# Edge sums of layers two and three in three PSUM banks

## The edit

In layers two and three the per-tile sums go round banks 5, 6 and 7, and each waits for the flush of the tile three before it instead of two. The transposes and the weight product of a window move from bank 7 to bank 4. The copy of the column numbers in bank 4 is gone; the comparison reads `iota` in SBUF, as layer one does. Layer one is unchanged. Two waits are added: before the first sum in bank 7 for the last bias of layer one, and before the first transpose in bank 4 for the last attribute copy.

```diff
--- before.py
+++ after.py
@@ -90,6 +90,14 @@
         def used_before(l, i):
 
             return l * ((NT + 1 - i % 2) // 2) + i // 2
+
+        def sum_bank(l, tile):
+
+            return bank[5 + tile % (2 if l == 0 else 3)]
+
+        def turn_bank(l):
+
+            return bank[7 if l == 0 else 4]
 
         def due(value):
 
@@ -805,7 +813,7 @@
                     act.wait_ge(S("flat_turned"), 2 * n + b + 1)
                     if n:
                         act.wait_ge(S("applied"), n)
-                    a.activation(turned[:, b * 512:(b + 1) * 512], bank[7], ACT.Copy).then_inc(S("turn_copied"), 1)
+                    a.activation(turned[:, b * 512:(b + 1) * 512], turn_bank(l), ACT.Copy).then_inc(S("turn_copied"), 1)
 
                 if l == 0:
                     for q in range(5):
@@ -1140,9 +1148,13 @@
                         tile = 4 * Q + k
                         if k % 2 == 0:
                             pe.wait_ge(S("msg_ready"), l * 2 * QB + 2 * Q + k // 2 + 1)
-                        if l or tile >= 2:
-                            pe.wait_ge(S("flushed_b"), l * TB + max(0, tile - 1))
-                        m.matmul(bank[5 + tile % 2][:, :AC], oneh[:, Q % 2, k, :], msg[:, Q % 2, k, :], start=True, stop=True)\
+                        if l:
+                            pe.wait_ge(S("flushed_b"), l * TB + max(0, tile - 2))
+                            if l == 1 and tile == 2:
+                                pe.wait_ge(S("biased"), NT)
+                        elif tile >= 2:
+                            pe.wait_ge(S("flushed_b"), tile - 1)
+                        m.matmul(sum_bank(l, tile)[:, :AC], oneh[:, Q % 2, k, :], msg[:, Q % 2, k, :], start=True, stop=True)\
                             .then_inc(S("summed"), 1)
                 if l == 0:
                     for q in range(4):
@@ -1156,13 +1168,15 @@
                         if n:
                             pe.wait_ge(S("turn_copied"), 2 * n)
                             pe.wait_ge(S("biased"), n)
+                        if n == NT:
+                            pe.wait_ge(S("attr_ready"), QB)
                     else:
                         pe.wait_ge(S("turn_copied"), 2 * n + 1)
                         pe.wait_ge(S(f"xw_loaded{i % 2}"), 16 * used_before(l, i) + 16)
                     for r in (2 * b, 2 * b + 1):
                         rows = flat[:, r, :] if r < R else xw[:, i % 2, :]
                         for c in range(2):
-                            last = m.transpose(bank[7][:, (2 * (r % 2) + c) * P:(2 * (r % 2) + c + 1) * P], rows[:, c * P:(c + 1) * P], ident)
+                            last = m.transpose(turn_bank(l)[:, (2 * (r % 2) + c) * P:(2 * (r % 2) + c + 1) * P], rows[:, c * P:(c + 1) * P], ident)
                     last.then_inc(S("flat_turned"), 1)
 
                 def apply(i):
@@ -1172,7 +1186,7 @@
                     if n == 0:
                         pe.wait_ge(S("layer_w_loaded"), 16 * 13)
                     for r in range(8):
-                        last = m.matmul(bank[7][:, :D], turned[:, r * P:(r + 1) * P], lw[:, l, r, :], start=(r == 0), stop=(r == 7))
+                        last = m.matmul(turn_bank(l)[:, :D], turned[:, r * P:(r + 1) * P], lw[:, l, r, :], start=(r == 0), stop=(r == 7))
                     last.then_inc(S("applied"), 1)
 
                 project(0)
@@ -1771,20 +1785,14 @@
             st.run(v.tensor_scalar(winB, winB, float(AC), None, ALU.mult))
             for l in range(LAYERS):
                 dve.wait_ge(S("acc_cleared"), NT + 1 + l * NT)
-                if l == 1:
-                    dve.wait_ge(S("attr_ready"), QB)
-                    st.run(v.tensor_copy(bank[4][:, :P], iota))
-
                 def flush_B(Q, k, wins):
-                    flush(Q, k, wins, bank[5 + k % 2], S("summed"), S("flushed_b"), l * TB)
-
-                column_numbers = bank[4][:, :P] if l else iota
+                    flush(Q, k, wins, sum_bank(l, 4 * Q + k), S("summed"), S("flushed_b"), l * TB)
 
                 def compare(Q):
 
                     h = Q % TURN
                     dve.wait_ge(S(f"fed{h}"), fed_before(l, h) + Q // TURN * 16 + 16)
-                    v.tensor_tensor(oneh[:, Q % 2, :, :], column_numbers.rearrange("p (a s) -> p a s", a=1).broadcast_to([P, 4, P]),
+                    v.tensor_tensor(oneh[:, Q % 2, :, :], iota.rearrange("p (a s) -> p a s", a=1).broadcast_to([P, 4, P]),
                                     rec[h][:, :, W_SEG:W_SEG + 1].broadcast_to([P, 4, P]), ALU.is_equal)\
                         .then_inc(S("seg_ready"), 1)
 
@@ -1813,7 +1821,7 @@
                     dve.wait_ge(S("applied"), n + 1)
                     if n:
                         dve.wait_ge(S("updated"), n)
-                    v.tensor_tensor(biased, bank[7][:, :D], vecs[:, l, :], ALU.add).then_inc(S("biased"), 1)
+                    v.tensor_tensor(biased, turn_bank(l)[:, :D], vecs[:, l, :], ALU.add).then_inc(S("biased"), 1)
                     dve.wait_ge(S("biased"), n + 1)
                     dve.wait_ge(S(f"xw_loaded{h}"), 16 * used_before(l, i) + 16)
                     if l < LAYERS - 1:
```

## The program it belongs to

```python
ew = edge_attr @ edge_w + edge_b
for l in range(3):
    residual = x
    msg = relu(x[src] * ew)
    out = zeros((n, D))
    for i in range(3):                      # relations
        h = segment_sum(msg * rel_masks[i][:, None], dst, num_segments=n)
        out = out + (h * inv_cnt[i][:, None]) @ weights[l, i]
    out = out + x @ roots[l] + biases[l]
    x = residual + relu(out)
```

## The kernel as it stood

| | |
|---|---|
| median of 3 runs | 8136.19 us (8126.48 to 8164.12) |
| profiled execution | 8155.21 us, span 8153.4 us |
| TensorE products, busy | 5213.0 us (64%) |
| VectorE busy | 4252.4 us (52%) |
| GpSimd busy | 4092.0 us (50%) |
| ScalarE busy | 2292.0 us (28%) |
| sums, 5136 half products (line 1145) | 1897.7 us, idle before them 1587.1 us |
| flushes, 2568 (line 1658) | 1081.1 us, idle before them 935.2 us |
| multiplications, 1284 (line 1799) | 826.3 us, idle before them 1164.1 us |
| gathers, 2568 (line 602) | 2455.6 us, idle before them 2305.7 us |
| granted TensorE clock, mean | 0.772 of full speed |

### One profiled run, no edit

How to read it: one execution, slowest core, us unless ns; L and a number is a source line. 1 busy time by engine, 2 the same in 40 slices (tenths; PEclk the granted TensorE clock), 3 DMA queues, 4 the chain that set the end, 5 groups by cost and what they waited for, 6 DMA issues and landing times.

```text
span 8153.4 us, 89353 instructions
## 1 busy us (share of the span) xinstructions
PE 5213.0 (64%) x24982; PEld 3189.4 (39%) x24982; DVE 4252.4 (52%) x9659; ACT 2292.0 (28%) x5880; POOL 4092.0 (50%) x4199
## 2 busy tenths in 40 slices
PE   5256666577778735666666665666666566666658
PEld 1133333255555523444444443333433333333335
DVE  6665555455555524355555554555555455555553
ACT  0034444344444411222222221222222122222221
POOL 2344444556565671255555555555555455555520
PEclk9577777677777857878777777888788777777779
DMA  3010000123222310233333333333333333333320
GB/s 111 15 30 17 17 17 15 41 80 82 81 78 78 82 36 16 90 98 101 101 100 98 99 93 95 103 103 105 102 107 105 86 99 102 97 100 102 99 67 16
DMA packets 444939, 624.91 MB, mean 77 GB/s; under 512 B 97034, under 2 KB 330196, under 8 KB 444499
## 3 DMA queue, kind: packets, MB, share of 16 engines
q0 software_dynamic: 187648, 457.52, 20.4%
q1 hardware_dynamic: 250100, 159.14, 6.8%
q10 hardware_dynamic: 6754, 2.96, 0.2%
HBM read 556.32 MB, written 62.94 MB: 76 GB/s over the span
## 4 chain that ended last, share of the span: by engine, by line
PE 29%; DVE 15%; issue 10%; another core or an unknown queue 10%; ACT 2%; DVEq 2%; DMA 0%; SPq 0%; POOL 0%; ACTq 0%; POOLq 0%
PE banks L1145 16%; DVE acc_mem L1658 6%; DVE z_mem L1799 5%; PE banks L1175 4%; PE banks L1133 3%; PE banks L1088 2%; PE banks L1078 2%; PE banks L1130 1%; ACT z_mem L787 1%; DVE z_mem L1787 1%; DVE acc_mem L1601 1%; PE banks L1165 1%; DVEq L1658 1%; PE banks L1021 0%
## 5 line engine op out<-in xcount | busy, mean ns | idle before, releaser
L602 POOL DMA_INDIRECT sort_mem<-x_d,x_mem x2568 | 2455.6, 956 | 2305.7 <-DVE z_mem L1799 1047.4
L1145 PE MATMUL banks<-z_mem 128*128 128x257 f32 x5136 | 1897.7, 503 | 1587.1 <-DVE acc_mem L1658 1143.1
L1145 PEld LDWEIGHTS banks<-z_mem 128*128 128x128 f32 x5136 | 1068.8, 239 | 2375.1 <-issue 1220.8
L1658 DVE TENSOR_TENSOR acc_mem<-acc_mem,banks 128x257 f32 x2568 | 1081.1, 421 | 935.2 <-PE banks L1145 494.7
L1799 DVE TENSOR_TENSOR z_mem<-banks,sort_mem 128x512 f32<-128x512 f32 x1284 | 826.3, 686 | 1164.1 <-remote 631.5
L787 ACT ACTIVATE z_mem<-z_mem 128x512 f32<-128x512 f32 x1284 | 768.4, 628 | 1959.2 <-DVE z_mem L1799 1436.9
L560 POOL DMA_INDIRECT recB_d<-acc_mem,sort_mem x740 | 741.1, 1002 | 907.3 <-DVE sort_mem L1390 691.2
L569 POOL DMA_INDIRECT acc_mem<-h_d,xnt_mem x808 | 829.4, 1027 | 532.2 <-PE banks L1021 315.1
L1021 PE MATMUL banks<-acc_mem,xnt_mem 128*128 128x257 f32 x1616 | 670.6, 532 | 393.5 <-issue 203.9
L979 PE MATMUL banks<-xnt_mem,acc_mem 125*128 125x512 f16 (+1 forms) x3200 | 676.0, 376 | 368.8 <-ACT acc_mem L661 275.3
L979 PEld LDWEIGHTS banks<-xnt_mem,acc_mem 125*128 125x128 f16 x3200 | 341.4, 108 | 681.9 <-DVE xnt_mem L1503 309.0
(11 more groups left out here) (342 smaller groups left out, 5557.2 us busy)
## 6 DMA issues: line engine op xcount, KB each, us to landing
x_mem<-recB_d SPq DMA_DIRECT2D x642, 68.0 KB
sort_mem<-x_d,x_mem POOLq DMA_INDIRECT x2568
x_mem<-at_d SPq DMA_DIRECT2D x428, 64.0 KB
at_d<-x_mem SPq DMA_DIRECT2D x214, 64.0 KB
acc_mem<-h_d,xnt_mem POOLq DMA_INDIRECT x808
x_mem<-x_d SPq DMA_DIRECT2D x100, 128.0 KB
acc_mem<-in_edge_attr SPq DMA_DIRECT2D x40, 312.5 KB
recB_d<-acc_mem,sort_mem POOLq DMA_INDIRECT x740
```

What stands on the lines that cost most here:

```text
L602: pool.indirect_dma_start(out=xg[h % XG][:, k, :], out_offset=None, in_=x_ds[l % 2], in_offset=bass.IndirectOffsetOnAxis(ap=reci[h][:, k, ...
L1145: m.matmul(bank[5 + tile % 2][:, :AC], oneh[:, Q % 2, k, :], msg[:, Q % 2, k, :], start=True, stop=True)\
L1658: v.tensor_tensor(a_, a_, bank_[:, :AC], ALU.add).then_inc(flushed, 1)
```

## Timing with the edit

New time over old: 1.0034, so close to no change.

The changed kernel takes 8178.37 us (median of 29 runs) against 8151.89 us for the kernel before in the same comparison: ratio 1.0034, 95% interval 1.0024 to 1.0044. Its profiled execution has a span of 8195.6 us.

What follows compares the result with a forecast made beforehand. The prediction took layers two and three as a ring of gather, multiply and sum with slack in each member. Of a bound near 280 us, some 125 would arrive, less 20 for the comparison: 8030 us, 7930 to 8130 in 8 of 10.

Steps and rivals of the forecast that it cites:

- 0.65 us per group of flush wait: Layers two and three: VectorE's idle time until TensorE has summed, 115.7 us over 179 groups; bound near 280 us over 428 groups.
- a bit under half: Share of the near 280 us bound expected to arrive, some 125 us; the wait for rows takes some back.
- 20 us would be paid for the SBUF comparison: Layers two and three: comparison reading SBUF costs VectorE 0.02 us and GpSimd 0.1 us per group, charged as 20 us.
- The link itself: Third and fourth products wait for flushes; with three banks only the fourth waits, so 0.5 to 0.9 us leaves.
- GpSimd idle 1.7 us per group for the multiplication: Layers two and three: GpSimd issues gathers about 5 us of a 6.7 us group, then idles until VectorE has multiplied.
- VectorE 1.1 us for what I took for gathered rows: Layers two and three: VectorE's wait for rows, 201.3 us over 179 groups, expected to take back some of the saving.
- the strongest way to the other side: GpSimd's issue and gather latency pace the stage; saving returns as row waits, comparison adds 0.1 us per group: 8180 us.
- No change to speak of (within 0.5%): Whole kernel: time within 0.5% of the kernel before, chance 0.19; faster by over 0.5% 0.72, slower 0.09.
- the 26 that the prediction had read from layer one: GpSimd's gathers took 975 ns in layer one, whose comparison reads SBUF, against 949 ns.

## Looking back

### Why the prediction was wrong

**What was forecast.** 8030 us against the 8136.19 known then, 1.3% faster: 0.65 us per group of flush wait would go, a bit under half of it would arrive, and 20 us would be paid for the SBUF comparison. Measured: 8178.37 us against 8151.89, ratio 1.0034 (1.0024 to 1.0044).

**The main cause.** Layers two and three move at the pace that GpSimd's bursts of gathers and the stalls with them set, 6.7 to 7.0 us per group, and not at that of the work of VectorE and TensorE. With two of the four gathers of each group left out, the kernel before fell from 8038.34 to 7194.96 us. In that state the third bank brought 156 us more (7038.91 us); with all gathers it brought nothing. In the changed kernel VectorE's wait before the flush fell by 188 us (309.5 to 121.9), and its wait before the multiplication that the profile calls remote rose by 230 us (478.2 to 707.9). The records of the signals between the engines show what that wait is: every one of the 120 before and 157 after ended with a signal of TensorE that came at least 1.5 us (3 us in the median before) after the recorded end of the product. With half the gathers such late signals were nearly gone (6 of 2209 recorded, against 466 of 1789).

**The link itself was right.** The prediction said that with a third bank a group's third product no longer waits for its first flush, and that 0.5 to 0.9 us of one product leaves there. So it is: after a stall the next multiplication comes 4.3 us later instead of 5.2, in the median. The size of the idle time was nearly right too: it put 0.65 us per group there, the two layers had 0.72 (309.5 us over 428 groups), and 188 us, or 0.44 us per group, went. But the gain doesn't stay. From one multiplication to the next, the quick groups of layer three (lower quartile) went from 5.2 to 4.3 us and the slow ones (upper quartile) from 8.6 to 9.4, with a mean of 7.0 us in both kernels.

**The step that failed is "I expect a bit under half", some 125 us that would arrive.** None did. I read the idle times of the engines as reserves of each: GpSimd idle 1.7 us per group for the multiplication, VectorE 1.1 us for what I took for gathered rows, and the sum of the flush waits as time that leaves the path. They are one cycle. In its commonest form it lasts 13.7 us for two groups: eight gathers issued back to back (9.9 us), some 1.7 us until VectorE multiplies, 1.3 us of multiplication and 0.8 us until GpSimd resumes. Flushes, products and projections run inside the 9.9 us and had time there already. Shortening them lets VectorE reach the same point earlier and stand there longer. The prediction named a pace set by GpSimd and the latency of its gathers as the strongest way to the other side and put it at 8180 us. That the kernel ended at 8178 is in part luck: the pace of the bursts holds, but the latency of the gathers and the price of the comparison, which made up the rest of that figure, do not. No change to speak of (within 0.5%), which is what came, had been given a chance of 0.19.

**A gather latency doesn't set the pace either.** With GpSimd allowed three groups ahead instead of four the kernel took 8027.61 us against 8038.34: the time from issue to use shrank from about 20 to about 14 us and the time per group stayed (one run). And with the multiplication reading fixed data, free of any row, while all gathers were still issued, the kernel before kept its time (8015.67 against 8015.77 us) and its stalls (440.1 us).

**The charge of 20 us for the comparison was wrong.** With the comparison alone moved to SBUF the ratio was 0.9992 (0.9976 to 1.0008). The instruction did take about 20 ns longer (704 against 683 ns), and the mean gather took 7 ns more (963 against 956 ns), not the 26 that the prediction had read from layer one, but neither is worth anything that could be measured. The Trainium skill (SBUF — State Buffer, "Who interferes with whom") says that a VectorE instruction with two SBUF inputs contends with a GpSimd instruction that reads SBUF. The trace agrees in sign, with those 7 ns a gather.

**Where the 0.3% come from.** The early products make them (a group's third product no longer waits for the first flush), not the bank places. With everything of the change but its early products (each again waits for the flush two before it) the kernel took 8120.52 us (ratio 0.9986), the changed one beside it 8163.69 (1.0025). Set against each other these two are 43 us apart. The loss is all in layer two: 1474.8 and 1478.7 us in two traces with early products, 1431.9 and 1430.5 without; layer three is the same within 5 us. In layer two of the changed kernel the multiplication waits for a late signal (over 0.5 us) 83 times instead of 63. The stretches of three groups between two such waits take 22.1 us instead of 19.8 in the median, and 17 of them make 39 us, by that estimate nearly all of the loss. Why a stretch of three gets longer was not isolated.

**What stays open.** Why TensorE's signals come late while GpSimd issues a burst of gathers. It isn't the latency of the rows, which the runs with three groups ahead and with fixed data rule out; nor the data transfer alone: early in layer two of the kernel before no byte moved any more from 4943 us on (0 GB/s), while the multiplication waited until 4945.28. VectorE wasn't short of instructions: it went on within 0.04 us of the last of three signals, recorded at 4945.16, 4945.20 and 4945.24 for products whose records end between 4930.12 and 4934.63. Whether TensorE finished late or its signals were held on the way, no run tells. That late signals take the saving rests on these records and on the runs with half the gathers; no run had all gathers and prompt signals. Open too is why with fixed data the changed kernel is 61 us faster than the kernel before (7954.32 against 8015.67 us).

### What to carry to other kernels

Where three engines each show idle time that another one releases, ask which work repeats with a fixed period and write that cycle out before a saving is booked; 13.7 us per two groups was in the timeline before. Test a pace by taking half of the suspected traffic away, in both kernels: 7194.96 us instead of 8038.34 told what sets the pace, and 7038.91 against 7194.96 what the change could bring without it. And don't read a "remote" wait as the DMA that the instruction names; take the dependence away and see whether the wait goes, and look up which signal came last.

### What the runs showed of the hardware that was not expected

- While GpSimd issues gathers back to back, signals of TensorE reach VectorE late: 466 of 1789 recorded ones over 1.5 us after the recorded end of their product, the latest by 15 us, against 6 of 2209 with half the gathers. VectorE stalls on them also in instructions that depend on no gather (440.1 us in layers two and three with fixed data), and goes on mostly 1.5 to 2 us after the last gather. With half as many gathers such waits are 8.6 us. Signals of VectorE and ScalarE weren't late.
- A group's own gathers are fast when no others are queued before them: in layer two the first multiplication starts at 4918.17 us, 1.9 us after its last gather's issue ended at 4916.29 and 2.8 us after it began. The Trainium skill (DMA: Bandwidth & Descriptors, "Anatomy of one DMA — SWDGE (gpsimd) path") gives about 2.0 us as the fixed cost of such a DMA, from its dispatch to the signal; the trace lies near it, the 2.8 us from the issue's start being above it.
- TensorE's granted clock in layers two and three was 0.80 and 0.77 of 2.4 GHz with all gathers and 0.98 and 0.94 with half of them, where TensorE is busy 745 of 990 us instead of 914 of 1432. In a pause without products, from 4935 to 4945 us, it was 0.50, the lower level of 1.2 GHz. The mean half product of layer two went from 500 to 421 ns. So part of the 10.5% of that run may come back through the clock: a stage that stalls between short bursts seems to pay for its stall twice. How much was not isolated.
